# Input in loads of 2, 2 and 4 sequences, fewer unread matmuls and a new order of the queues, in a gated attention and feed-forward kernel

### What does this kernel compute?

```python
# x, ctx: (64, 128, 256) f32;  8 heads of 32
q, k = layernorm(x), ctx;  v = ctx
ifg = concat([q, k, v]);  ig = ifg @ igate_w.T + igate_b;  fg = ifg @ fgate_w.T + fgate_b
cs = cumsum(log_sigmoid(fg));  log_D = where(tril, cs[s] - cs[t], -inf) + ig[t]
m = max_t(log_D);  C = (q_h @ k_h.T) / sqrt(32) * exp(log_D - m)
norm = maximum(abs(C.sum(-1)), exp(-m));  h = (C / (norm + 1e-6)) @ v_h
x = x + layernorm(h) * ln_scale
y = bit_linear(layernorm(x), w1)                # tokens rounded to 8 bits, weights to -1, 0, 1
y = silu(depthwise_conv1d(y, conv_w) + conv_b)  # three taps along the sequence, 1024 channels
out = x + bit_linear(y, w2)
```

### Which lines change?

x and context come in three loads each, of sequences 0 and 1, 2 and 3, and 4 to 7, x and context in turn. Statistics and the reciprocal deviation are taken for each load. TensorE's queue begins with 9 unread matmuls, the first transposes and 3 more unread matmuls, where it had 19. The first pairs are turned in the order context 0, x 0, context 1, x 1 (`UNIT`), where it was context 0, context 1, x 0, x 1. The queues of all four engines are put in another order; the computation is otherwise the same. The diff, cut: the orders are shown in full only up to the first values.

```diff
-    WARM = 19
+    WARM = 9
+    WARM_NEXT = 3
...
-        x_landed = [sem(f"x_landed{g}") for g in range(GROUPS)]
-        ctx_landed = [sem(f"ctx_landed{g}") for g in range(GROUPS)]
+        LOADS = ((0, 2), (2, 2), (4, 4))
+        LOAD_OF = {i: k for k, (first, n) in enumerate(LOADS) for i in range(first, first + n)}
+        x_landed = [sem(f"x_landed{k}") for k in range(len(LOADS))]
+        ctx_landed = [sem(f"ctx_landed{k}") for k in range(len(LOADS))]
...
-        UNIT = ((True, 0), (True, 1), (False, 0), (False, 1), (True, 2), (True, 3), (False, 2), (False, 3))
+        UNIT = ((True, 0), (False, 0), (True, 1), (False, 1), (True, 2), (True, 3), (False, 2), (False, 3))
...
-            load_x(0)
-            load_context(0)
-            load_x(1)
-            load_context(1)
+            for k, (first, n) in enumerate(LOADS):
+                mine = slice(first, first + n)
+                sp.dma_start(x_in[:, mine, :], x[mine].rearrange("b s d -> s b d")).then_inc(x_landed[k], 16)
+                sp.dma_start(ctx_rows[:, mine, :], ctx_in[mine].rearrange("b s d -> s b d")).then_inc(ctx_landed[k], 16)
...
             keep_warm(WARM)
+            turn_qk(0)
+            keep_warm(WARM_NEXT)
             turn_gate_weights()
-            turn_qk(0)
             turn_qk(1)
             gate(0)
-            gate(1)
             turn_qk(2)
             turn_qk(3)
-            turn_qk(4)
+            gate(1)
             gate(2)
             gate(3)
-            gate(4)
+            turn_qk(4)
+            score(0, 0)
             turn_qk(5)
             turn_qk(6)
-            score(0, 0)
+            gate(4)
+            gate(5)
             turn_qk(7)
-            gate(5)
             gate(6)
+            exponents(0, 0)
             gate(7)
-            exponents(0, 0)
             exponents(0, 1)
             score(0, 1)
             exponents(1, 0)
+            turn_floor(0)
             exponents(1, 1)
+            values(0)
+            exponents(2, 0)
...
             first_constants()
+            more_constants()
             clear_heads()
-            more_constants()
+            rstd_x(0)
             gate_weights()
-            rstd_x(0)
             rstd_x(1)
             copy_vals(0)
+            rstd_x(2)
+            copy_vals(1)
...
             norm_x(0)
             norm_x(1)
+            stats_x(1)
             norm_x(2)
             norm_x(3)
-            stats_x(1)
+            stats_x(2)
             norm_x(4)
             norm_x(5)
             gate_min(0)
+            gate_sums(0)
             norm_x(6)
+            gate_max(0)
+            floor_logs(0)
             norm_x(7)
-            gate_sums(0)
-            gate_max(0)
             gate_parts(0)
             spread_parts(0, 0)
             spread_parts(0, 1)
+            weigh(0, 0)
             gate_min(1)
-            floor_logs(0)
```

More of the change, by code:

```diff
@@ L616, in _ @@
             exponents(1, 0)
+            turn_floor(0)
             exponents(1, 1)
+            values(0)
+            exponents(2, 0)
             score(1, 0)
-            turn_floor(0)
-            values(0)
+            total_weights()
             score(1, 1)
+            exponents(2, 1)
+            values(1)
+            exponents(3, 0)
             score(2, 0)
[L623 to L626, removed]
+            exponents(3, 1)
             score(2, 1)
-            total_weights()
+            exponents(4, 0)
+            values(2)
+            turn_weights(0, 0)
             score(3, 0)
-            exponents(3, 1)
-            values(2)
+            turn_weights(0, 1)
             score(3, 1)
+            exponents(4, 1)
+            values(3)
+            turn_weights(0, 2)
             score(4, 0)
-            values(3)
+            exponents(5, 0)
+            score(4, 1)
+            turn_weights(0, 3)
             turn_floor(1)
[L636 to L641, removed]
+            turn_weights(1, 0)
+            values(4)
             exponents(5, 1)
             score(5, 0)
-            values(4)
+            exponents(6, 0)
             score(5, 1)
-            turn_weights(0, 2)
-            turn_weights(0, 3)
-            exponents(6, 0)
+            turn_weights(1, 1)
+            values(5)
+            turn_weights(1, 2)
+            exponents(6, 1)
             score(6, 0)
[L650 to L653, removed]
+            exponents(7, 0)
             score(6, 1)
-            turn_weights(1, 2)
             turn_weights(1, 3)
+            turn_ffn_in(0)
             values(6)
-            turn_ffn_in(0)
-            exponents(7, 0)
             turn_ffn_in(1)
+            turn_ffn_in(2)
+            score(7, 0)
+            turn_ffn_in(3)
             exponents(7, 1)
-            score(7, 0)
-            turn_ffn_in(2)
-            turn_ffn_in(3)
             score(7, 1)
@@ L674, in _ @@
             stream_decay(4)
+            turn_hidden(0, 0)
             turn_ffn_in(4)
-            turn_hidden(0, 0)
+            hidden(0, 7)
             turn_hidden(1, 0)
-            hidden(0, 7)
             turn_ffn_in(5)
+            hidden(1, 0)
             turn_hidden(2, 0)
+            hidden(1, 1)
+            hidden(1, 2)
+            stream(2)
             turn_hidden(3, 0)
-            hidden(1, 0)
             stream(2)
-            hidden(1, 1)
-            stream(2)
[L686 to L695, removed]
+            turn_hidden(0, 1)
+            hidden(1, 3)
+            turn_hidden(1, 1)
+            turn_hidden(2, 1)
+            hidden(1, 4)
+            stream(1)
+            hidden(1, 5)
+            turn_ffn_in(6)
+            hidden(1, 6)
+            stream(2)
+            turn_ffn_in(7)
             turn_hidden(3, 1)
-            turn_ffn_in(6)
-            turn_ffn_in(7)
+            hidden(1, 7)
             turn_hidden(4, 0)
-            hidden(1, 7)
             hidden(2, 0)
@@ L706, in _ @@
             turn_back(1, 0)
+            hidden(2, 2)
             turn_back(1, 1)
-            hidden(2, 2)
+            turn_hidden(4, 1)
             hidden(2, 3)
+            ffn_out(0)
             hidden(2, 4)
-            turn_hidden(4, 1)
+            ffn_out(1)
             turn_hidden(5, 1)
-            ffn_out(0)
+            turn_back(2, 0)
             hidden(2, 5)
+            turn_back(2, 1)
             hidden(2, 6)
-            turn_back(2, 0)
-            ffn_out(1)
+            turn_back(3, 0)
+            turn_hidden(6, 0)
             hidden(2, 7)
-            turn_back(2, 1)
-            turn_hidden(6, 0)
-            turn_back(3, 0)
+            turn_back(3, 1)
             turn_hidden(7, 0)
-            turn_back(3, 1)
+            ffn_out(2)
+            turn_back(4, 0)
+            ffn_out(3)
             turn_hidden(6, 1)
             turn_hidden(7, 1)
-            ffn_out(2)
-            turn_back(4, 0)
             turn_back(4, 1)
-            ffn_out(3)
             turn_back(5, 0)
             turn_back(5, 1)
+            ffn_out(4)
+            ffn_out(5)
             turn_back(6, 0)
             turn_back(6, 1)
-            ffn_out(4)
             turn_back(7, 0)
-            ffn_out(5)
             turn_back(7, 1)
@@ L917, in _ @@
             act.preload_act_table_set("natural_log_exp_and_others")
+            fill_rows()
             clear_heads()
+            copy_qk(0)
+            place_gate_weights()
+            copy_qk(1)
             fill_keys()
[L920 to L923, removed]
             copy_qk(2)
             copy_qk(3)
-            copy_qk(4)
             spread_heads(0, 1)
             log_sigmoid(0)
+            copy_qk(4)
             copy_qk(5)
             copy_qk(6)
+            sum_weights(0)
             copy_qk(7)
-            spread_heads(1, 1)
-            log_sigmoid(1)
+            sum_weights(1)
             decays(0, 0)
             floor_of(0)
+            log_sigmoid(1)
             decays(0, 1)
+            sum_weights(2)
+            decays(1, 0)
+            spread_heads(1, 1)
+            decays(1, 1)
             spread_heads(2, 2)
[L938 to L941, removed]
             decays(2, 0)
-            sum_weights(2)
+            round_weights(0)
             decays(2, 1)
+            floor_of(1)
             decays(3, 0)
+            round_weights(1)
+            decays(3, 1)
+            copy_weights(0, 0)
+            decays(4, 0)
             spread_heads(4, 2)
-            decays(3, 1)
-            floor_of(1)
-            round_weights(0)
-            spread_heads(6, 2)
[L951 to L955, removed]
+            copy_weights(0, 1)
+            decays(4, 1)
+            norm_mid(0)
+            copy_weights(0, 2)
+            norm_mid(1)
+            spread_heads(6, 2)
+            copy_weights(0, 3)
             decays(5, 0)
             decays(5, 1)
-            copy_weights(0, 0)
-            copy_weights(0, 1)
-            copy_weights(0, 2)
             quantise_mid(0)
+            quantise_mid(1)
             decays(6, 0)
-            copy_weights(0, 3)
```

(140 more changed lines are left out.)

113 lines of the change are left out of this document (49 added, 64 removed).

### Where does the old version spend its time?

One profiled execution on the slowest core, in us unless ns is written; L12 is line 12 of the kernel. 1 busy time (PEld: TensorE's weight loads), 2 busy tenths in 40 slices (PEclk: granted clock), 3 DMA queues, 4 the chain that ended last, 5 costly groups with the idle time before them and its releaser, 6 DMA issues.

```text
span 108.7 us, 2159 instructions; the slowest of 8 cores (107.4 to 108.7 us)
## 1 busy us (share of the span) xinstructions
PE 96.9 (89%) x703; PEld 72.3 (67%) x703; DVE 91.3 (84%) x258; ACT 90.4 (83%) x165; POOL 50.6 (47%) x95
## 2 busy tenths in 40 slices
PE   0999899999999999999999998778897599989790
PEld 0999789774757768575895382256566488968680
DVE  0655832999999999999999999999999999999751
ACT  0860889879998999998989598999999999997740
POOL 7934180000008698854778362638127927660000
PEclk9999999999999999999999999999999999999999
DMA  1989999300000000000000000000000000002124
GB/s 8 222 192 309 349 294 246 4 1 6 2 3 3 11 0 0 0 3 0 0 6 0 0 3 0 0 0 0 0 6 0 0 0 0 6 0 100 66 83 146
DMA packets 7187, 5.62 MB, mean 52 GB/s; under 512 B 2680, under 2 KB 6904, under 8 KB 7176
## 3 DMA queue, kind: packets, MB, share of 16 engines
q1 hardware_dynamic: 7072, 5.43, 17.6%
q10 hardware_dynamic: 104, 0.05, 0.5%
HBM read 4.39 MB, written 1.05 MB: 50 GB/s over the span
## 4 chain that ended last, share of the span: by engine, by line
PE 58%; DVE 34%; issue 2%; ACT 2%; POOL 2%; POOLq 0%; DVEq 0%; ACTq 0%
PE score L488 11%; PE bank L502 11%; DVE hid L1421 10%; PE bank L359 7%; DVE hid L1428 7%; DVE mx L1436 6%; PE bank L411 4%; PE bank L590 3%; PE hidden L411 3%; PE bank L397 2%; PE bank L573 2%; PE bank L459 2%; PE bank L438 2%; PE hidden L590 2%; PE bank L478 2%
## 5 line engine op out<-in xcount | busy, mean ns | idle before, releaser
L502 PEld LDWEIGHTS bank<-vals,cmat 128*128 128x128 f32 x128 | 15.4, 192 | 1.6 <-issue 0.5
L488 PE MATMUL score<-q_heads,qk 128*128 128x512 f32 x32 | 16.5, 606 | 0.0
L1097 POOL TENSOR_SCALAR ve<-mv 128x1 f32<-128x1 f32 (+2 forms) x14 | 3.2, 227 | 26.7 <-DVE mv L1351 17.5
L502 PE MATMUL bank<-vals,cmat 128*128 128x33 f32 x128 | 15.2, 273 | 0.0
L536 PE MATMUL hidden<-xt,w1t 128*128 128x256 f16 (+1 forms) x64 | 11.3, 312 | 0.9 <-DVE hid L1428 0.5
L882 ACT ACTIVATE hid<-hidden,conv_bias,tap 128x256 f32<-128x256 f32 (+1 forms) x16 | 10.2, 660 | 1.9 <-PE hidden L536 1.8
L803 ACT ACTIVATE q_heads<-qk 32x512 f32<-32x512 f32 (+1 forms) x20 | 10.8, 539 | 0.2
L1307 DVE SCALAR_TENSOR_TENSOR cmat<-score,decay 128x512 f32<-128x512 f32 x16 | 10.8, 674 | 0.0
L908 ACT ACTIVATE hq<-bank 128x512 f16<-128x512 f16 x16 | 9.2, 611 | 1.7 <-PE bank L573 1.5
L1098 POOL TENSOR_TENSOR rs<-ve,half_neg 128x1 f32<-128x1 f32 (+2 forms) x14 | 9.7, 695 | 1.2
L359 PE MATMUL bank<-ident_f 128*128 128x128 f32 x38 | 7.5, 388 | 2.9 <-POOL ident_h L1073 2.9
(11 more groups left out here) (155 smaller groups left out, 254.9 us busy)
## 6 DMA issues: line engine op xcount, KB each, us to landing
x_in<-in_x SPq DMA_DIRECT2D x2, 512.0 KB, 7.6
ctx_rows<-in_ctx SPq DMA_DIRECT2D x2, 512.0 KB, 9.2
hid<-in_w SPq DMA_DIRECT2D x1, 1024.0 KB, 12.8
hid<-in_w SPq DMA_DIRECT2D x2, 512.0 KB, 11.2
out<-mid SPq DMA_DIRECT2D x2, 256.0 KB, 2.5
out<-mid SPq DMA_DIRECT2D x4, 128.0 KB, 1.9
keys<-parts SPq DMA_DIRECT2D x18, 2.0 KB
ln_row<-in_ln_scale SPq DMA_DIRECT2D x1, 128.0 KB, 9.1
```

What stands on the lines that cost most here:

```text
L488: pe.matmul(b_score[:, c, :], qk[:, i, KC + c, :], q_heads[:, i % RING, c].rearrange("p r s -> p (r s)"), start=True, stop=True).then_inc( ...
L502: mm = pe.matmul(b_cell[:, CELL * h:CELL * (h + 1)], cmat[:, i % 2, h // HALF, h % HALF, :], vals[:, i, h, :], start=True, stop=True)
```

### What were the times without the change?

| | before |
|---|---|
| time, median of 3 runs | 110.7 us (110.48 to 111.2) |
| span of the profiled execution, slowest core | 108.7 us |
| spans of the 8 cores | 107.4 to 108.7 us |
| TensorE (PE) busy | 96.9 us, 89% |
| VectorE (DVE) busy | 91.3 us, 84% |
| ScalarE (ACT) busy | 90.4 us, 83% |
| GpSimd (POOL) busy | 50.6 us, 47% |
| chain that ended last | PE 58%, DVE 34%, issue 2%, ACT 2%, POOL 2% |
| load of 4 sequences, issue to landing | x 7.6 us, context 9.2 us (medians) |

### Faster or slower?

The edit cost 0.82% of the run time.

The changed kernel took 112.12 us (median of 12 runs, 111.18 to 113.64) against 111.12 us for the kernel before (12 runs, 110.48 to 111.76). The ratio is 1.0082, with a 95% interval of 1.005 to 1.0114: it is slower by 0.8%, where 1.6% faster was forecast. The ratio leaves out one slow run of the changed kernel, of 113.64 us.

What follows compares the result with a forecast made beforehand. TensorE was taken to set the pace in the head until 57.88 us, VectorE afterwards. Gates 2.3 us earlier, less 0.5 us for slower early work, gave about 1.8 us: 108.9 us, 1.6% faster, range 107.5 to 110.8 us.

Steps and rivals of the forecast that it cites:

- TensorE can start its real work some 2 to 3 us earlier: Head, TensorE: real work could start near 7.5 us instead of after the unread matmuls end at 10.40 us, up to 2.9 us.
- The first gates come 2.3 us earlier, and the lead is handed on: Head to end: sequences 2 and 3 normalised near 10.7 us, first gates about 2.3 us earlier, VectorE passing the lead on.
- 0.5 us off for early work in the slower stretch: Head, TensorE: seven unread matmuls in the microsecond from 6 us, ten from 9 us, so early real work loses 0.5 us.
- The queues from 24 to 96 us are full, so the reordering is worth nothing on balance: Queues from 24 to 96 us: they are full, so reordering there was given nothing on balance.
- The rival at 111.8 us: Early matmuls: gaps keep TensorE slow through the gates, costing 2 to 3 us, new order adds waits; no own chance given.

### Why was the prediction wrong?

The main cause of the measured outcome is the new order of the calls behind the first 20 us. With the new loads, the 12 unread matmuls and the new order only to 20 us, and the old order behind, the kernel took 110.10 us against 111.47 us, 1.1% less than the kernel before. With all of the new order it took 0.8% more. The head gained; the order behind took back 1.9%, some 2 us. Which of its calls cost this is open.

- **TensorE can start its real work some 2 to 3 us earlier.** Right. Its first real transposes went from 10.33 to 6.42 us and its first gate products from 12.11 to 9.97 us on the profiled cores, and the gates of sequences 0 to 3 were read at 15.9 us in place of 17.8 us (medians of the cores). It needs both parts: with the small loads alone the time did not move (ratio 1.0021), and with loads of four sequences in the changed kernel TensorE stood idle and the time was 116.48 us.
- **The first gates come 2.3 us earlier, and the lead is handed on.** The first half was about right: they came 1.9 us earlier, and 2.5 us with the new order only to 20 us. This was partly luck, since the 2.3 us did not follow from the times given for it (10.7 us against 11.40 us for the last normalised sequence is 0.7 us). The second half was too large. Sequences 4 to 7 come with the last load, which did not get earlier (its statistics start at 11.1 us before and 11.7 us after, medians of the cores). With the old order behind 20 us their gates were read at 22.3 us in place of 23.3 us, and the median of the core spans went from 108.3 to 107.0 us in the timed runs. So the head was worth 1.0 to 1.4 us at the end, not 1.8 us.
- **0.5 us off for early work in the slower stretch.** Not seen. (The 7 and 10 matmuls per microsecond that it was read from are records; an unread matmul shows as two of them.) Four transposes took 0.60 us at 6.42 us in the changed kernel, and 0.60 us at 14.90 us in the kernel before.
- **The queues from 24 to 96 us are full, so the reordering is worth nothing on balance.** This is the step that failed: the term that was put at nothing measured 1.9%, some 2 us, and turned a gain of 1.1% into a loss of 0.8%. Full queues mean that little is to be gained by filling them; they do not mean that another order is free. With the full new order VectorE is busy for 93.4 us with the same 258 instructions that take it 91.6 us with the new order only to 20 us (medians of the cores), and the span is 108.7 us in place of 107.1 us. One detour was tested: in the new order VectorE has the first decay weighting ahead of the second group's gates. With three calls put back (on TensorE the last gate product before the first decay exponents, on ScalarE the second log-sigmoid before the first decays, on VectorE the second group's gates before the first weighting) the gates were read at 22.1 us in place of 23.1 us and the time was 0.6% lower, but the typical core gained only 0.2 us. So this detour is a small part at most of what the typical core lost.
- **The rival at 111.8 us: gaps among the early matmuls slow TensorE, and the new order adds waits behind.** Its time lies near the measured 112.12 us, but its first half did not happen. TensorE's longest wait in the changed kernel up to 60 us is 1.05 us, ahead of the first gate products, and the granted clock was 0.998 or above on all cores of the profiled execution. The mechanism exists: with loads of four sequences TensorE waited 1.5 and 1.4 us in the head on core 0, its granted clock was 0.50 from 12 to 16 us, and the time was 116.48 us. The second half, a cost of the new order, is what came, without the slow clock.

A second part is the spread of the cores, which the prediction did not consider. In VectorE's new queue, as in the old, the statistics and two normalisations of sequences 4 to 7 stand before the first group's gates, which are now ready earlier. On cores where that load landed late the end was late too: statistics at 13.4 us and a span of 110.0 us, at 12.6 and 12.7 us and 109.2 us, at 11.9 us or earlier and 108.5 to 108.7 us. In the kernel before, a core whose statistics began at 13.0 us ended at 108.2 us, as its other cores did. With the new order only to 20 us such a core ended at 107.7 us, the latest of the eight (106.9 to 107.7 us). That the late load is the cause was not tested alone. The time is that of the slowest core, and the median of the slowest core went from between 108.8 and 109.1 us to 109.7 us while the typical one went from between 108.1 and 108.3 us to 108.6 us.

What stays open is which calls behind 20 us cost the typical core its time. A kernel with the new order going on to about 31 us took 111.78 us against 111.05 us, 0.7% more than the kernel before, but it does not place the loss ahead of 31 us: behind its cut TensorE waits 0.53 us, VectorE 0.6 us and ScalarE 2.7 us on every core, waits that the changed kernel does not have. In the changed kernel VectorE starts the row sums of sequences 1 and 2 (its first step on the values of a sequence) at 32.3 and 37.5 us, level with the 32.3 and 37.4 us of the new order only to 20 us, and that of sequence 4 at 48.3 us, 1.2 us later than there. ScalarE's sums of the weights, which run from 17.9 us in place of 28.8 us and stand before its copies of the queries of sequence 1 by heads (25.8 us, against 20.3 us), had therefore cost nothing that shows by 37.5 us.

Between 36 and 48 us the traces do show a new loss. One pass of VectorE over the weights, moved to where GpSimd finishes a cell, slows GpSimd, and VectorE then waits for the result. A second pass falls beside GpSimd's power of a deviation. On all eight cores VectorE waits about 0.63 us near 38 us and 0.60 us near 48 us for GpSimd; in the kernel before and with the new order only to 20 us it waits there for no engine over 0.3 us. That would account for 0.8 us (1.23 us of waits against 0.44 us with the new order only to 20 us) of the 1.2 us, but it was not tested alone. The changed kernel's timeline, core 4:

```profile
37.22 1.22 DVE L1245 TENSOR_SCALAR hid<-hid 128x2048 f32<-128x2048 f32 x1
...
39.75 0.43 DVE L1372 BATCH_NORM_STATS2 st<-mid 128x6 f32<-128x256 f32 x1 [0.63 <-POOL mid L1114]
...
49.27 0.43 DVE L1372 BATCH_NORM_STATS2 st<-mid 128x6 f32<-128x256 f32 x1 [0.60 <-POOL mid L1114]
```

```profile
37.40 1.51 POOL L1113 TENSOR_TENSOR hcell<-hcell,rs 128x256 f32<-128x256 f32 x1
...
41.86 1.77 POOL L1092 TENSOR_TENSOR rs<-ve,half_neg 128x2 f32<-128x2 f32 x1
...
45.35 0.62 POOL L1113 TENSOR_TENSOR hcell<-hcell,rs 128x256 f32<-128x256 f32 x1
```

The same GpSimd multiplication takes 1.51 us beside the wide VectorE instruction and 0.62 us without it. The power of two columns takes 1.77 us beside the second pass and 0.71 us without one. The Trainium skill ("SBUF — State Buffer", section "SBUF: two separate sides") has VectorE, for some of its instructions, and GpSimd share one pair of ports, and whichever starts first holds the pair for its whole instruction. The trace agrees for the first pass: it starts ahead of the multiplication, which ends 0.5 us after it. In the second case GpSimd had started 0.5 us ahead of the pass and was the one held up all the same. In the kernel before, the first pass fell beside GpSimd work of 1.54 us at 41.14 us, and VectorE went on without a wait.

### What carries over to other kernels?

Follow a lead from group to group: here 2.5 us at the first group's gates were 1.0 us at the second's and about as much at the end. In queues that are full, a new order is a change of its own with a price of its own; test it apart from the head. The cut for such a test must leave no engine without work, and this has to be checked in its trace: a wait of 0.5 us of TensorE behind a cut at 31 us came with a loss that was not the changed kernel's. When the slowest core sets the time, look at what each core had to spare before the first late load, since a lead that depends on that load can turn the scatter of the landings into time.

### What did the runs show of the hardware?

TensorE's clock fell after a wait of 1.9 us, and not on every core. In a kernel with the new head that went over to the old order at about 24 us, TensorE waited 1.9 us near 27 us on all eight cores; on core 4 the granted clock stayed at 1.00 (2.4 GHz) and its span was 111.2 us, on six others it was 0.50 (1.2 GHz) for 3 to 10 us, and on core 7 it stayed at 0.50 from 30 to 60 us, with a span of 124.2 us. The Trainium skill ("TensorE: Matmul & The Clock Gate", section "HAM oscillation — how this bites in real kernels") describes such falls after waits between bursts of matmuls; the traces agree, on seven cores of eight. New to me was that on core 7 the clock did not come back while TensorE was busy in every stretch shown, for at least 30 us.
